# One SBUF array of 514 numbers per tile, split into two arrays of 256 and 258

## The chip, the cores and the metric

The kernel runs on one core of a Trainium2 chip. The metric is the time of one execution on the device, in microseconds (us). Matrix products run on TensorE (PE in the profile, its weight loads PEld), the rest on VectorE (DVE), ScalarE (ACT), GpSimd (POOL) and the DMA queues, which SyncE (SP) and ACT issue.

## What is computed

Two graph layers on 8192 nodes with 256 features. `adj` is a dense 8192 x 8192 float32 matrix, mostly zeros.

```python
h = jnp.maximum(_layernorm(x), 0.0)
x = x + relu(adj @ (max(sign(h), 0) @ sign(weight).T))          # layer 1
h = jnp.maximum(_layernorm(x), 0.0)
head = (adj > 0); head = head / max(sqrt(sum(head * head, -1)), 1e-12)
inc = adj + head
x = x + (inc @ h) / sum(inc, -1)                                  # layer 2
```

## The kernel before

Rows of `adj` are taken in 16 groups of 512. Within a group the 8192 columns are taken in 32 batches of two tiles of 128, so a batch is a 128 x 1024 block of numbers, 4 KB in each partition. Batches come into `adj` (8 slots), and every number is split into a rounded part (`hi`, type float32r, 4 slots) and the left-over part (`lo`, 4 slots); TensorE multiplies both and adds the products in PSUM.

The kernel has a short start (the products `sign` x `sign`, written to SBUF as "xw"), then a first pass over all 16 groups (layer 1), then a second pass over them (layer 2).

**First pass** (`batch1`, lines 694 and 700). The weights are pieces of `hi` or `lo`, the moving operand is one tile of xw with two columns of ones behind it: 258 columns. A batch has 8 matmuls with `hi`, then 8 with `lo`. While group g runs, ACT and DVE finish group g-1: they make `h`, its rounded part (`h_high`, line 289) and the left-over part (`h_low`, line 549), which goes to DRAM (`hlo_scratch`). In the last group and at the start of the second pass the left-over parts are loaded back, eight tiles at a time, over the places of xw that are done with (`load_h_lo`, line 315).

**Second pass** (`batch2`, lines 748 and 754). Here the weights are pieces of 128 columns of a tile's `h`, two rounded and two left-over ones, and the moving operand is half a batch of `hi` or `lo`, 512 columns. A batch has 8 matmuls with `hi` (per tile: first half rounded, first half left-over, second half rounded, second half left-over) and then 4 with `lo` (rounded ones only). The moving data come from DVE (`make_inc`, lines 593 and 605), ACT (the rounding, line 373) and POOL (the left-over part, line 253). Once in a group the 8 transposes of `turn_back` (line 763) stand between two batches.

All order is written out by hand; engines meet by semaphores alone. The array that the change touches is `feats`, the first array in SBUF, of 64 tiles with 514 numbers each: 256 rounded features, then 256 numbers that are xw in the first pass and the left-over parts in the second, then two ones. A tile takes 2056 bytes of each partition. Behind it stand `adj` (32768 bytes), `hi` and `lo` (16384 bytes each).

Of the kernel before, what the change touches and what calls it, by code (L numbers as in the profile page):

```python
# [21 lines left out]
F32 = mybir.dt.float32  # L22
F32R = mybir.dt.float32r
# [4 lines left out]
P = 128  # L28
TILES = 4
GW = TILES * P  # L30
JB = 2
BATCH = JB * GW
SLOTS = 8
PARTS = 4
# [7 lines left out]
def two_layers(nc, x, x_t, adj_p, w_t, out):  # L42
    N, D = x.shape
    KD = D // P
    J = N // P
    G = N // GW
    NB = J // JB
    K1 = G * NB
    LOADS = NB // SLOTS
    ROW = 2 * D + 2  # L50
    assert D == 2 * P and G % XTS == 0 and NB == 32 and NB % SLOTS == 0 and TILES * D == BATCH

    x1_dram = nc.dram_tensor("x1_scratch", [N, D], F32, kind="Internal").ap()
# [5 lines left out]
    hlo_v = hlo_dram.rearrange("(t p) d -> p t d", p=P)  # L59
# [5 lines left out]
    with ExitStack() as ctx:  # L65
        def sb(name, shape, dt=F32):
            return ctx.enter_context(nc.sbuf_tensor(name, shape, dt))

        def sem(name):
            return ctx.enter_context(nc.semaphore(name))  # L70

        feats = sb("feats", [P, J, ROW], F32R)
        adj = sb("adj_ring", [P, SLOTS, BATCH])
        hi = sb("hi_ring", [P, PARTS, BATCH], F32R)
        lo = sb("lo_ring", [P, PARTS, BATCH], F32R)
        inc = sb("inc_ring", [P, INCS, BATCH])
        xg = sb("x_group", [P, 2, TILES, D])
        h = sb("h_group", [P, TILES, D])
        hlo = sb("h_lo", [P, TILES, D], F32R)
# [19 lines left out]
        deg2 = sb("degree2", [P, TILES])  # L99
        ps = ctx.enter_context(nc.psum_tensor("ps", [P, 8, 512], F32))  # L100

        masks = inc[:, 0, :].bitcast(U8).rearrange("p (s e) -> p s e", s=MASKS)
        counts = inc[:, 1, 0:GW].bitcast(U8).rearrange("p (s e) -> p s e", s=2)
        folded = inc[:, 1, GW:GW + GW // 2].bitcast(BF16)
# [8 lines left out]
        consts = sem("consts")  # L113
# [34 lines left out]
        hlo_in = sem("hlo_in")  # L148
# [12 lines left out]
        def xw_banks(q):  # L161
            return ps[:, 2 + 2 * q:4 + 2 * q, :]

        def acc1(q, t, a, b):
            return ps[:, 4 * q + t, a:b]
# [9 lines left out]
        def acc2_t(q, f):  # L175
            return ps[:, 4 + 2 * q + f, :]
# [60 lines left out]
        @block.gpsimd  # L237
        def _(pool):
            nc.gpsimd.memset(avg[:], 1.0 / D).then_inc(consts, 1)
            nc.gpsimd.memset(ones[:], 1.0).then_inc(consts, 1)  # L240
            nc.gpsimd.memset(feats[:, :, 2 * D:ROW].bitcast(F32), 1.0).then_inc(consts, 1)
            nc.gpsimd.memset(deg[:], 0.0).then_inc(parts_free, PARTS)
            nc.gpsimd.memset(deg2[:], 0.0).then_inc(acc_free, 2)
            nc.gpsimd.memset(ncol[:], 0.0).then_inc(consts, 1)
            nc.gpsimd.memset(eye[:], 1.0).then_inc(eye_ones, 1)
            pool.wait_ge(eye_ones, 1)
            nc.gpsimd.affine_select(eye[:], eye[:], [[-1, P]], ALU.is_equal, 0.0, base=0,
                                    channel_multiplier=1).then_inc(consts, 1)

            for n in range(0, K1 // PARTS):  # L250
                for s in range(PARTS):
                    pool.wait_ge(hi_ready, K1 + PARTS * n + s + 1)
                    nc.gpsimd.tensor_tensor(lo[:, s, :], inc[:, s % INCS, :], hi[:, s, :].bitcast(F32),  # L253
                                            ALU.subtract).then_inc(lo_ready, 1)

        @block.scalar
        def _(act):
# [3 lines left out]
            for i in range(0, G // 2):  # L261
                for q in range(2):
                    act.wait_ge(xw_ready, 2 * i + q + 1)
                    nc.scalar.activation(feats[:, bass.ds((2 * i + q) * TILES, TILES), D:2 * D],  # L264
                                         xw_banks(q).rearrange("p b (t d) -> p (b t) d", d=D),
                                         ACT.Copy).then_inc(xw_stored, 1)

# [18 lines left out]

            def h_high(c, q):
                act.wait_ge(h_ready, TILES * (c + 1))
                nc.scalar.activation(feats[:, bass.ds(c * TILES, TILES), 0:D], h[:],
                                     ACT.Copy).then_inc(hhi_ready, 1)  # L290
                act.wait_ge(x1_ready, c + 1)
                act.dma_start(x1_v[:, bass.ds(c * TILES, TILES), :], xg[:, q, :, :]).then_inc(x1_stored, 16)
# [17 lines left out]
            def load_h_lo(m):  # L310
                tiles = slice(8 * m, min(8 * m + 8, J - TILES))
                act.wait_ge(hlo_stored, 16 * min(2 * m + 2, G - 1))
                if m:
                    act.wait_ge(hlo_in, 16 * m)
                act.dma_start(feats[:, tiles, D:2 * D].bitcast(F32), hlo_v[:, tiles, :]).then_inc(hlo_in, 16)

            def group1(g, q, chain=True, first_chain=False, last=False):
                c, cq = g - 1, 1 - q
                for b in range(NB):
                    split1(g, b)  # L320
                    if chain:
                        if b == 13:
                            take_roots(c)
                        if b in (18, 20, 22, 24):
                            take_h(c, cq, (b - 18) // 2)
                        if b == 23:
                            store_norms(c, cq, first=first_chain)
                        if b == 26:
                            h_high(c, cq)
                        if b == 30:  # L330
                            store_h_lo(c)
                    if last and b % 4 == 3 and b > 4:
                        load_h_lo(b // 4 - 1)
                if chain and not last:
                    act.wait_ge(x1_stored, 16 * g)
                    load_x(g + 1, cq)
# [92 lines left out]
        def _(dve):  # L429
# [114 lines left out]
            def h_low(c, first=False, straight=False):  # L544
                dve.wait_ge(hhi_ready, c + 1)
                if not (first or straight):
                    dve.wait_ge(hlo_stored, 16 * c)
                to = feats[:, (G - 1) * TILES:, D:2 * D] if straight else hlo[:]
                nc.vector.tensor_tensor(to, h[:], feats[:, bass.ds(c * TILES, TILES), 0:D].bitcast(F32),
                                        ALU.subtract).then_inc(hlo_ready, 1)  # L550

            def group1(g, q, chain=True, first_chain=False):
# [94 lines left out]
        def _(pe):  # L647
            mm = nc.tensor.matmul
# [39 lines left out]
            def batch1(g, b, q):  # L688
                k = g * NB + b
                pe.wait_ge(hi_ready, k + 1)  # L690
                for j in range(JB):
                    for t in range(TILES):
                        at = j * GW + t * P
                        mm(acc1(q, t, 0, D + 2), hi[:, b % PARTS, at:at + P], feats[:, JB * b + j, D:ROW],  # L694
                           start=b == 0 and j == 0, stop=False, skip_group_check=True)
                pe.wait_ge(lo_ready, k + 1)
                for j in range(JB):
                    for t in range(TILES):
                        at = j * GW + t * P
                        ins = mm(acc1(q, t, 0, D + 2), lo[:, b % PARTS, at:at + P], feats[:, JB * b + j, D:ROW],  # L700
                                 start=False, stop=False, skip_group_check=True)
                ins.then_inc(parts_free, 1)

# [30 lines left out]
            def batch2(g, b, q, first=False):  # L734
                k = g * NB + b
                if first:
                    if b % 2 == 0:
                        pe.wait_ge(hhi_ready, b // 2 + 1)
                    if b % 4 == 0:
                        pe.wait_ge(hlo_in, 16 * (b // 4 + 1))  # L740
                    if b == NB - 2:
                        pe.wait_ge(hlo_ready, G)
                pe.wait_ge(hi_ready, K1 + k + 1)
                for j in range(JB):
                    for f in range(KD):
                        for part in range(2):
                            at = part * D + f * P
                            mm(acc2_t(q, f), feats[:, JB * b + j, at:at + P],  # L748
                               hi[:, b % PARTS, j * GW:(j + 1) * GW],
                               start=b == 0 and j == 0 and part == 0, stop=False, skip_group_check=True)  # L750
                pe.wait_ge(lo_ready, K1 + k + 1)
                for j in range(JB):
                    for f in range(KD):
                        ins = mm(acc2_t(q, f), feats[:, JB * b + j, f * P:(f + 1) * P],  # L754
                                 lo[:, b % PARTS, j * GW:(j + 1) * GW], start=False, stop=False,
                                 skip_group_check=True)
                ins.then_inc(parts_free, 1)
# [47 lines left out]
```

## Time and profile before

| | us |
|---|---|
| three runs | 2517.74, 2514.98, 2519.15 (median 2517.74) |
| the profiled execution, its own time | 2516.7 |
| its span, first to last instruction | 2515.0 |
| start, until the first matmul of the first pass | 56.3 |
| TensorE's granted clock, share of full speed over the span | 0.995 |

The profile is one execution. A matmul's duration in it is longer than the step from one matmul to the next, since matmuls overlap; a change of its duration can still be compared with a change of the step.

### The profile page before, as it was taken

Reading aid. Unit: us, or ns where it says so; the run is one execution under the profiler, and the core shown is the slowest. Engines: PE = TensorE matmul, PEld = TensorE weight load, DVE = VectorE, ACT = ScalarE, POOL = GpSimd, SP = SyncE. Lnnn points to the kernel's source line nnn. Section 1 sums busy time; section 2 is a strip of 40 time slices with the busy share of each in tenths; the row PEclk is TensorE's granted clock in tenths of the full one; section 3 lists DMA queues with packets and bytes.
Section 4 is the critical chain, followed back from the end, with each engine's and each line's share of the span. In section 5 each row is a group of like instructions: output and inputs, shape, how many; then the busy total and the mean of one; then the engine's idle time right before and its main releaser. Section 6 shows DMA issues by size and latency. Waiting matters only on the chain.

```text
span 2515.0 us, 40086 instructions
## 1 busy us (share of the span) xinstructions
PE 2483.3 (99%) x14736; PEld 2186.1 (87%) x14736; DVE 2258.6 (90%) x3648; ACT 1502.7 (60%) x1571; POOL 1234.4 (49%) x524
## 2 busy tenths in 40 slices
PE   8999999999999999899999999999999999999999
PEld 4999999999999999878888888888888888888887
DVE  4899999999999999799899898888898989988996
ACT  4899999999999999634334334334333333333333
POOL 0000000000000000179888888888888888888886
PEclk9999999999999999999999999999999999999999
DMA  7888888888888889956666566566656656656662
GB/s 238 283 289 306 299 299 299 298 297 297 299 297 300 296 301 315 341 182 222 199 197 206 192 208 203 193 212 199 208 198 200 208 187 207 209 193 211 195 201 85
DMA packets 204229, 601.66 MB, mean 239 GB/s; under 512 B 18368, under 2 KB 66816, under 8 KB 204032
## 3 DMA queue, kind: packets, MB, share of 16 engines
q1 hardware_dynamic: 152080, 545.59, 65.1%
q10 hardware_dynamic: 51952, 53.52, 6.6%
q8 instruction: 115, 1.88, 0.3%
q14 instruction: 82, 0.67, 0.1%
HBM read 574.36 MB, written 24.67 MB: 238 GB/s over the span
## 4 chain that ended last, share of the span: by engine, by line
PE 95%; DMA 2%; DVE 1%; issue 1%; ACT 1%; POOL 0%; ACTq 0%; DVEq 0%; SPq 0%
PE ps L748 37%; PE ps L694 19%; PE ps L700 19%; PE ps L754 18%; DMA feats<-hlo_scratch 1%; PE ps L653 1%; PE ps L763 1%; PE ps L663 1%; DVE inc_ring L605 0%; DVE ps L593 0%; ACT hi_ring L271 0%; ACT inc_ring L275 0%; DMA inc_ring<-x_t 0%; DMA x_group<-x 0%; POOL lo_ring L253 0%
## 5 line engine op out<-in xcount | busy, mean ns | idle before, releaser
L253 POOL TENSOR_TENSOR lo_ring<-inc_ring,hi_ring 128x1024 fp32r<-128x1024 f32 x512 | 1233.2, 2410 | 1265.1 <-ACT hi_ring L373 1261.7
L373 ACT ACTIVATE hi_ring<-inc_ring 128x1024 fp32r<-128x1024 f32 x512 | 543.6, 1062 | 877.9 <-PE ps L754 691.9
L748 PE MATMUL ps<-hi_ring,feats 128*128 128x512 f32 x4096 | 1037.6, 395 | 6.5 <-ACT hi_ring L373 5.0
L748 PEld LDWEIGHTS ps<-hi_ring,feats 128*128 128x128 f32 x4096 | 769.3, 188 | 189.4 <-issue 4.1
L605 DVE TENSOR_TENSOR inc_ring<-adj_ring,ps 128x512 f32<-128x512 f32 x1024 | 657.6, 684 | 111.5 <-POOL lo_ring L253 110.5
L456 DVE TENSOR_TENSOR lo_ring<-adj_ring,hi_ring 128x1024 fp32r<-128x1024 f32 x512 | 623.6, 1221 | 70.2 <-ACT hi_ring L271 68.3
L593 DVE SCALAR_TENSOR_TENSOR ps<-adj_ring,ps 128x512 f32<-128x512 f32 x1024 | 659.1, 690 | 0.0
L694 PE MATMUL ps<-feats,hi_ring 128*128 128x258 f32 x4096 | 580.4, 285 | 11.7 <-ACT hi_ring L271 11.7
L271 ACT ACTIVATE hi_ring<-adj_ring 128x1024 fp32r<-128x1024 f32 x512 | 537.6, 1054 | 84.6 <-PE ps L700 60.2
L700 PE MATMUL ps<-feats,lo_ring 128*128 128x258 f32 x4096 | 577.5, 284 | 0.0
L754 PE MATMUL ps<-lo_ring,feats 128*128 128x512 f32 x2048 | 558.6, 395 | 1.2 <-POOL lo_ring L253 1.2
L694 PEld LDWEIGHTS ps<-feats,hi_ring 128*128 128x128 f32 x4096 | 529.7, 190 | 12.3 <-ACT hi_ring L271 6.2
L700 PEld LDWEIGHTS ps<-feats,lo_ring 128*128 128x128 f32 x4096 | 529.3, 190 | 0.0
L754 PEld LDWEIGHTS ps<-lo_ring,feats 128*128 128x128 f32 x2048 | 385.2, 188 | 91.4 <-POOL lo_ring L253 2.9
L275 ACT ACTIVATE inc_ring<-adj_ring 128x1024 uint8<-128x1024 f32 x384 | 399.7, 1041 | 0.0
L473 DVE TENSOR_TENSOR inc_ring<-inc_ring 128x512 uint16<-128x512 uint16 x496 | 208.1, 419 | 0.1
L453 DVE TENSOR_SCALAR inc_ring<-adj_ring 128x1024 uint8<-128x1024 f32 x112 | 77.0, 688 | 0.0
L612 DVE SCALAR_TENSOR_TENSOR x_group<-ps,inv_degree,x_group 128x256 f32<-128x256 f32 x64 | 26.6, 477 | 36.9 <-PE ps L763 36.9
L284 ACT ACTIVATE h_group<-x_group,ln_shift,inv_root 128x256 f32<-128x256 f32 x64 | 37.6, 587 | 0.0
L264 ACT ACTIVATE feats<-ps 128x1024 fp32r<-128x1024 f32 x16 | 16.4, 1025 | 31.0 <-PE ps L663 31.0
L436 DVE TENSOR_TENSOR h_group<-inc_ring,ps 128x1024 bf16<-128x1024 f32 x8 | 9.8, 1221 | 18.9 <-PE ps L653 18.9
L501 DVE BATCH_NORM_STATS2 bn_parts<-x_group 128x6 f32<-128x256 f32 x64 | 24.0, 418 | 0.0
(52 smaller groups left out, 294.6 us busy)
## 6 DMA issues: line engine op xcount, KB each, us to landing
adj_ring<-adj_packed SPq DMA_DIRECT2D x1024, 512.0 KB, 4.3
x_group<-x ACTq DMA_DIRECT2D x16, 512.0 KB, 7.4
x_scratch<-x_group ACTq DMA_DIRECT2D x16, 512.0 KB, 6.3
x_group<-x_scratch ACTq DMA_DIRECT2D x16, 512.0 KB, 5.0
out<-x_group ACTq DMA_DIRECT2D x16, 512.0 KB, 5.3
hlo_scratch<-h_lo ACTq DMA_DIRECT2D x15, 512.0 KB, 4.9
feats<-hlo_scratch ACTq DMA_DIRECT2D x7, 1024.0 KB, 10.0
inc_ring<-x_t SPq DMA_DIRECT2D x8, 512.0 KB, 3.9
```

The source lines that it names most:

```text
L253: nc.gpsimd.tensor_tensor(lo[:, s, :], inc[:, s % INCS, :], hi[:, s, :].bitcast(F32), ALU.subtract).then_inc(lo_ready, 1)
L271: nc.scalar.activation(hi[:, b % PARTS, :], adj[:, b % SLOTS, :], ACT.Copy).then_inc(hi_ready, 1)
L275: nc.scalar.activation(masks[:, b % MASKS, :], adj[:, b % SLOTS, :], ACT.Sign).then_inc(act_masked, 1)
L373: nc.scalar.activation(hi[:, b % PARTS, :], inc[:, b % INCS, :], ACT.Copy).then_inc(hi_ready, 1)
L456: nc.vector.tensor_tensor(lo[:, b % PARTS, :], adj[:, b % SLOTS, :], hi[:, b % PARTS, :].bitcast(F32), ALU.subtract).then_inc(lo_ready, 1)
L473: nc.vector.tensor_tensor(total, total, masks[:, b % MASKS, :].bitcast(U16), ALU.add).then_inc(counted, 1)
L593: nc.vector.scalar_tensor_tensor(out=u_ps[:, j, :], in0=adj[:, b % SLOTS, tiles[j]], scalar=0.0, in1=norm_ps(q), op0=ALU.is_gt, op1=ALU.mu ...
L605: nc.vector.tensor_tensor(inc[:, b % INCS, tiles[j]], adj[:, b % SLOTS, tiles[j]], u_ps[:, j, :], ALU.add).then_inc(inc_ready, 1)
L694: mm(acc1(q, t, 0, D + 2), hi[:, b % PARTS, at:at + P], feats[:, JB * b + j, D:ROW], start=b == 0 and j == 0, stop=False, skip_group_check ...
L700: ins = mm(acc1(q, t, 0, D + 2), lo[:, b % PARTS, at:at + P], feats[:, JB * b + j, D:ROW], start=False, stop=False, skip_group_check=True)
L748: mm(acc2_t(q, f), feats[:, JB * b + j, at:at + P], hi[:, b % PARTS, j * GW:(j + 1) * GW], start=b == 0 and j == 0 and part == 0, stop=Fal ...
L754: ins = mm(acc2_t(q, f), feats[:, JB * b + j, f * P:(f + 1) * P], lo[:, b % PARTS, j * GW:(j + 1) * GW], start=False, stop=False, skip_gro ...
```

## The change

`feats` is replaced by two arrays. `hhi` holds the rounded features, 256 numbers (1024 bytes) a tile. `xw` holds the products and their two ones, 258 numbers (1032 bytes) a tile. The left-over parts get no room of their own: `h_rest` is a second view of the first 64 x 256 numbers of `xw`, packed at 1024 bytes a tile, so tile j of `h_rest` lies over xw tiles of number j or lower. The two arrays together are as large as `feats` (64 x 2056 = 64 x 1024 + 64 x 1032 = 131584 bytes), so all that stands behind them stays where it was.

```diff
-        feats = sb("feats", [P, J, ROW], F32R)
+        hhi = sb("h_high", [P, J, D], F32R)
+        xw = sb("xw_and_ones", [P, J, D + 2], F32R)
...
+        h_rest = xw[:].rearrange("p j e -> p (j e)")[:, 0:J * D].rearrange("p (j d) -> p j d", d=D)
...
-            nc.gpsimd.memset(feats[:, :, 2 * D:ROW].bitcast(F32), 1.0).then_inc(consts, 1)
+            nc.gpsimd.memset(xw[:, :, D:D + 2].bitcast(F32), 1.0).then_inc(consts, 1)
...
-                    nc.scalar.activation(feats[:, bass.ds((2 * i + q) * TILES, TILES), D:2 * D],
+                    nc.scalar.activation(xw[:, bass.ds((2 * i + q) * TILES, TILES), 0:D],
...
-                nc.scalar.activation(feats[:, bass.ds(c * TILES, TILES), 0:D], h[:],
+                nc.scalar.activation(hhi[:, bass.ds(c * TILES, TILES), :], h[:],
...
-                act.dma_start(feats[:, tiles, D:2 * D].bitcast(F32), hlo_v[:, tiles, :]).then_inc(hlo_in, 16)
+                act.dma_start(h_rest[:, tiles, :].bitcast(F32), hlo_v[:, tiles, :]).then_inc(hlo_in, 16)
...
-                to = feats[:, (G - 1) * TILES:, D:2 * D] if straight else hlo[:]
-                nc.vector.tensor_tensor(to, h[:], feats[:, bass.ds(c * TILES, TILES), 0:D].bitcast(F32),
+                to = h_rest[:, (G - 1) * TILES:, :] if straight else hlo[:]
+                nc.vector.tensor_tensor(to, h[:], hhi[:, bass.ds(c * TILES, TILES), :].bitcast(F32),
...
-                        mm(acc1(q, t, 0, D + 2), hi[:, b % PARTS, at:at + P], feats[:, JB * b + j, D:ROW],
+                        mm(acc1(q, t, 0, D + 2), hi[:, b % PARTS, at:at + P], xw[:, JB * b + j, :],
...
-                        for part in range(2):
-                            at = part * D + f * P
-                            mm(acc2_t(q, f), feats[:, JB * b + j, at:at + P],
+                        for part in (hhi, h_rest):
+                            mm(acc2_t(q, f), part[:, JB * b + j, f * P:(f + 1) * P],
                                hi[:, b % PARTS, j * GW:(j + 1) * GW],
-                               start=b == 0 and j == 0 and part == 0, stop=False, skip_group_check=True)
+                               start=b == 0 and j == 0 and part is hhi, stop=False, skip_group_check=True)
...
-                        ins = mm(acc2_t(q, f), feats[:, JB * b + j, f * P:(f + 1) * P],
+                        ins = mm(acc2_t(q, f), hhi[:, JB * b + j, f * P:(f + 1) * P],
```

No instruction is added, removed or moved on any engine, and every wait stays; only addresses change. A batch of the second pass is on TensorE the same twelve matmuls in the same order; its eight `hi` matmuls now take their weights from `hhi` and from `h_rest` in turn, its four `lo` matmuls from `hhi`. The DMA that loads the left-over parts has the same rows of 256 numbers, as many as before, with another step between them at its target.

## Rows read from the trace of the kernel before

**Rows 1.** The page: the span, busy time by engine, the chain that ended last.

```profile
span 2515.0 us, 40086 instructions
...
PE 2483.3 (99%) x14736; PEld 2186.1 (87%) x14736; DVE 2258.6 (90%) x3648; ACT 1502.7 (60%) x1571; POOL 1234.4 (49%) x524
...
PE ps L748 37%; PE ps L694 19%; PE ps L700 19%; PE ps L754 18%; DMA feats<-hlo_scratch 1%; PE ps L653 1%; PE ps L763 1%; PE ps L663 1%; DVE inc_ring L605 0%; DVE ps L593 0%; ACT hi_ring L271 0%; ACT inc_ring L275 0%; DMA inc_ring<-x_t 0%; DMA x_group<-x 0%; POOL lo_ring L253 0%
```

**Rows 2.** Busy time by stretch (start, first pass, its end, second pass).

```profile
core 0: us, PE busy (x) PEld busy (x) DVE busy (x) ACT busy (x) POOL busy (x), PEclk, DMA share, GB/s
0.00:56.00 56.00, 44.36 (x192) 24.36 (x192) 19.54 (x16) 19.17 (x19) 1.23 (x12) 0.99 0.71 240
56.00:994.00 938.00, 937.66 (x7838) 936.92 (x7839) 883.61 (x1419) 870.58 (x954) 0.00 (x0) 1.00 0.88 297
994.00:1057.00 63.00, 56.36 (x436) 55.81 (x434) 49.59 (x84) 44.82 (x51) 0.00 (x0) 0.92 0.96 345
1057.00:1157.00 100.00, 93.13 (x386) 73.09 (x387) 99.50 (x162) 40.12 (x43) 83.16 (x35) 0.98 0.64 213
...
1606.23:2506.00 899.77, 899.77 (x3919) 729.75 (x3918) 799.81 (x1305) 350.10 (x336) 764.92 (x318) 1.00 0.60 194
```

**Rows 3.** Groups of instructions, both passes: busy us, mean ns | idle before.

```profile
L748 PE MATMUL ps<-hi_ring,feats 128*128 128x512 f32 x4096 | 1037.6, 395 | 6.5 <-ACT hi_ring L373 5.0 <-DVE sums L496 1.4
L694 PE MATMUL ps<-feats,hi_ring 128*128 128x258 f32 x4096 | 580.4, 285 | 11.7 <-ACT hi_ring L271 11.7
L700 PE MATMUL ps<-feats,lo_ring 128*128 128x258 f32 x4096 | 577.5, 284 | 0.0
L754 PE MATMUL ps<-lo_ring,feats 128*128 128x512 f32 x2048 | 558.6, 395 | 1.2 <-POOL lo_ring L253 1.2
```

**Rows 4.** TensorE in order of time, second pass: start us, us.

```profile
1516.99 2.00 PE L748 MATMUL ps<-hi_ring,feats 128*128 128x512 f32 x8
1518.82 1.08 PE L754 MATMUL ps<-lo_ring,feats 128*128 128x512 f32 x4
1519.75 2.02 PE L748 MATMUL ps<-hi_ring,feats 128*128 128x512 f32 x8
1521.60 1.09 PE L754 MATMUL ps<-lo_ring,feats 128*128 128x512 f32 x4
...
1528.11 1.04 PE L763 MATMUL ps<-identity,h_group 128*128 128x128 f32 x8
1528.90 2.12 PE L748 MATMUL ps<-hi_ring,feats 128*128 128x512 f32 x8
...
1607.04 1.30 PE L748 MATMUL ps<-hi_ring,feats 128*128 128x512 f32 x5
```

**Rows 5.** Second-pass matmuls by weight tile: 0, 32; 16, 48; 16's first; 1.

```profile
L748 PE MATMUL ps<-hi_ring,feats 128*128 128x512 f32 x4 | 1.1, 390 | 0.0
...
L748 PE MATMUL ps<-hi_ring,feats 128*128 128x512 f32 x3 | 0.8, 389 | 0.0
...
L748 PE MATMUL ps<-hi_ring,feats 128*128 128x512 f32 x4 | 1.1, 397 | 0.0
...
L748 PE MATMUL ps<-hi_ring,feats 128*128 128x512 f32 x3 | 0.9, 397 | 0.0
...
L748 PE MATMUL ps<-hi_ring,feats 128*128 128x512 f32 x1 | 0.4, 404 | 0.0
...
L748 PE MATMUL ps<-hi_ring,feats 128*128 128x512 f32 x4 | 1.1, 393 | 0.0
```

**Rows 6.** The `lo` matmuls of weight tile 0 in one group, then a group's.

```profile
L754 PE MATMUL ps<-lo_ring,feats 128*128 128x512 f32 x2 | 0.6, 392 | 0.0
...
L754 PE MATMUL ps<-lo_ring,feats 128*128 128x512 f32 x125 | 34.2, 394 | 0.0
```

**Rows 7.** One group of the second pass (1516.95 to 1606.1 us), DVE and POOL.

```profile
L593 DVE SCALAR_TENSOR_TENSOR ps<-adj_ring,ps 128x512 f32<-128x512 f32 x64 | 41.2, 690 | 0.0
L605 DVE TENSOR_TENSOR inc_ring<-adj_ring,ps 128x512 f32<-128x512 f32 x64 | 41.1, 684 | 7.6 <-POOL lo_ring L253 7.5
L612 DVE SCALAR_TENSOR_TENSOR x_group<-ps,inv_degree,x_group 128x256 f32<-128x256 f32 x4 | 1.7, 478 | 1.5 <-PE ps L763 1.5
...
L253 POOL TENSOR_TENSOR lo_ring<-inc_ring,hi_ring 128x1024 fp32r<-128x1024 f32 x33 | 79.4, 2408 | 13.4 <-ACT hi_ring L373 13.3
```

**Rows 8.** ACT and DVE instructions that read or write `feats`, and their like.

```profile
L549 DVE TENSOR_TENSOR h_lo<-h_group,feats 128x1024 fp32r<-128x1024 f32 x15 | 18.3, 1219 | 0.0
L289 ACT ACTIVATE feats<-h_group 128x1024 fp32r<-128x1024 f32 x16 | 16.8, 1047 | 0.0
L264 ACT ACTIVATE feats<-ps 128x1024 fp32r<-128x1024 f32 x16 | 16.4, 1025 | 31.0 <-PE ps L663 31.0
L379 ACT ACTIVATE h_group<-ps 128x1024 f32<-128x1024 f32 x16 | 16.2, 1012 | 10.0 <-PE ps L754 10.0
...
L549 DVE TENSOR_TENSOR feats<-h_group,feats 128x1024 fp32r<-128x1024 f32 x1 | 2.2, 2244 | 0.0
```

**Rows 9.** DMA issues: KB each, median us to landing; then ACT's wait for them.

```profile
x_group<-x_scratch ACTq DMA_DIRECT2D x16, 512.0 KB, 5.0
feats<-hlo_scratch ACTq DMA_DIRECT2D x7, 1024.0 KB, 10.0
...
ACT hi_ring L271 <- DMA feats<-hlo_scratch: 11.9, 3, 6.3
```

More of the change, by code:

```diff
@@ L49, in two_layers @@
     LOADS = NB // SLOTS
-    ROW = 2 * D + 2
     assert D == 2 * P and G % XTS == 0 and NB == 32 and NB % SLOTS == 0 and TILES * D == BATCH
@@ L699, in batch1 @@
                         at = j * GW + t * P
-                        ins = mm(acc1(q, t, 0, D + 2), lo[:, b % PARTS, at:at + P], feats[:, JB * b + j, D:ROW],
+                        ins = mm(acc1(q, t, 0, D + 2), lo[:, b % PARTS, at:at + P], xw[:, JB * b + j, :],
                                  start=False, stop=False, skip_group_check=True)
```

## The prediction

> **What bounds the kernel now.** I read the page first: TensorE is busy 99% of the span, and the chain that ended last lies almost wholly on its four matmul lines, 748 and 754 (second pass) and 694 and 700 (first) [rows 1]. A busy TensorE is not one at its peak, so I went on to the stretches. From 56 to 994 us, and again from 1606 to 2506 us, the time with a matmul in flight is the time of the stretch within half a microsecond; only the start, the last group of the first pass (994 to 1057 us) and the first group of the second (1057 to 1157 us) have holes, and in that last one DVE is busy for 99.50 of 100 us [rows 2]. So outside those three places nothing counts but the step from one matmul to the next.
>
> Then the timeline. A group of the second pass starts at 1516.99 us and the next at 1607.04, 90.05 us later; its 8 transposes take 1528.90 - 1528.11 = 0.79 us [rows 4]. That leaves 89.26 us for 32 x 12 = 384 matmuls: 232.4 ns a step. The change touches nothing but addresses, so it pays only if this step, or the first pass's, depends on where an operand lies.
>
> **Does it?** I looked at the matmuls of single weight tiles. Tile j's weights start 2056j bytes into `feats`, plus 0, 512, 1024 or 1536. Now 2056 = 8 x 256 + 8, so in stretches of 256 bytes all four pieces of tile j start at place 8j, and tile 32 (65792 = 257 x 256 bytes further on) is back at tile 0's place. `hi` starts 131584 + 32768 bytes behind `feats`, which is 642 x 256, and its slots and halves are multiples of 2048: the moving operand always stands at tile 0's place.
>
> The rows: the four `hi` matmuls of tile 0 take 390 ns each, three of tile 32's 389; those of tile 16, half a stretch away, take 397, and of tile 48 again 397 [rows 5]. The mean over all 4096 is 395 [rows 3]. Shape, engine, and slot of `hi` are the same in all four cases (batches 0, 8, 16, 24 use slot 0). So the step does depend on the place of the weights within 256 bytes, by several nanoseconds, and the best of the places shown is the one where weights and moving operand coincide. It is no smooth rule: tile 1 takes 393 and the first matmul of tile 16 alone takes 404 [rows 5]. The step is seen to change with the duration: the hi matmuls of batch 0 (tiles 0 and 1) take 1518.82 - 1516.99 = 1.83 us, those of batch 1 1521.60 - 1519.75 = 1.85 [rows 4].
>
> Two pages of the Trainium skill speak against an effect, or for another. "TensorE: Matmul & The Clock Gate", in its Part 2 on what happens when a matmul is issued, says that the moving operand and the weight load have independent read ports and that loading the next weights takes no read bandwidth from the running matmul; by that the sum is 0, and the rows (390 against 397) disagree. "SBUF — State Buffer", in its section on Door 1, says that reads go in lines of 16 bytes and that each crossing costs; by that odd tiles, which start 8 bytes into a line, would be slow and all even ones alike, but tile 16 (397) is slower than tile 1 (393).
>
> **The change part by part.**
>
> *Second pass, weights.* Now tile j's pieces start at 1024j + 512f in `hhi` and at 65536 + 1024j + 512f in `h_rest`: multiples of 256 all. Every weight load of the second pass stands where tile 0's stands now. I therefore price every matmul by tile 0's rows.
> - Eight `hi` matmuls a batch: 390 - 395 = -5 ns each [rows 3, 5], -40 ns.
> - Four `lo` matmuls: tile 0's two take 392 [rows 6], the group's 394: -2 ns. But these two stand between loads of tile 1, so they show less than an unbroken row of such loads would. Bounds -2 and -5; I take the middle, -3.5, so -14 ns.
> - Sum -54 ns a batch. In groups 1 to 15, 480 batches, TensorE never waits: -25.9 us. In group 0 DVE sets the pace (99.50 of 100 us [rows 2]): 0.
>
> Bounds of this term: if `lo` shows no more than -2, -48 ns and -23.0 us; if all twelve go by the 389 of tile 32, -6 each, -72 ns and -34.6 us.
>
> *Can the others follow?* 54 ns x 32 = 1.7 us a group. DVE idles 7.5 us a group for POOL and 1.5 for the transposes, POOL idles 13.3 us for ACT [rows 7]. Both can give 1.7 us; neither becomes the bound before some 7 us a group.
>
> *First pass.* The moving operand, xw, started at 1024 + 2056j and now starts at 65536 + 1032j. In 256 bytes both are at 8j. The weights come from `hi` and `lo`, which stay. So lines 694 (285 ns) and 700 (284 ns [rows 3]) keep their times, tile by tile: 0. If line 694 and its twin moved at all, each ns of the 8192 steps would be 8.2 us; no row gives a reason in either direction.
>
> *ACT and DVE on the new arrays.* Runs of 1024 bytes become one run of 4096 in `hhi`. ACT writes 1024 numbers to `feats` in 1025 ns and to the unbroken `turned` in 1012 [rows 8]: at most 13 ns x 16, hidden in the start behind the products or between batches. DVE's subtraction reads `feats` with gaps at 1219 ns [rows 8], off the path in the first pass; its one slow piece (2244 ns) stands in DVE-bound group 0 and gains nothing that a row shows. 0.
>
> *The load of the left-over parts.* ACT waits 11.9 us for it in the last group of the first pass [rows 9], and this does reach TensorE: 56.36 of 63 us busy there [rows 2]. Its target is now unbroken, 8192 bytes a partition. But its source still comes in rows of 1024 bytes, and the load of x1, whose target is already unbroken and whose source is of the same form, takes 5.0 us for 512 KB, the rate of 10.0 for 1024 [rows 9]. 0; at most the 11.9 us of that wait would go, if landing became much quicker.
>
> **Sum.** 2516.7 - 25.9 = 2490.8 for the profiled execution; the median of the runs is 1.0 above that, so 2491.8, say 2492.
>
> **The rivals.**
> 1. *The place does not carry over: no change.* Tile 0's matmuls are few and come between tiles at other places; the differences between tiles may be a train of small collisions that evens out at any fixed place. For it: tile 1, 8 bytes off, already shows 393, and tile 0's `lo` only 392. Against it: 390 and 389 at both tiles of that place. The time is 2517.7. The page on TensorE, with its independent ports, would give this too.
> 2. *The fixed place is a bad one: slower.* Before, weights and columns meet at a place that shifts by 8 bytes a tile, and the mean is what the kernel pays. After, every load meets the stream in one and the same way, from two arrays 65536 bytes apart in turn instead of 1024. If that settles in a collision, all twelve matmuls pay it. At tile 16's rate it is +2 ns x 12 x 480 = +11.5 us, 2529; at its worst single matmul (404), +9 x 12 x 480 = +51.8 us, 2570. It decides as soon as the new mean lies above 395. Against it: the place itself is tile 0's, the cheapest shown.
> 3. *DVE or POOL becomes the bound*, which cuts the gain: from 7 us a group on, so not before -105 us in sum. Not counted.
> 4. *The load of the left-over parts gets quicker*, on top: up to -11.9 us, 2480 with the sum above. One in twenty, inside the forecast's low tail.
>
> **How the numbers follow.** Forecast (a gain by the place, 2483 to 2510, the lower end by -34.6 us, the upper by an effect of which a quarter is left): 0.55, as two tiles at one place agree, but few matmuls stand behind it. Rival 1: 0.28. Rival 2: 0.17, mild form as likely as strong. About 0.2% (5 us) is what measurement tells from no change. Faster 0.55, same 0.28, slower 0.17. The range runs from 2483 to 2525: it holds the forecast and no change, and leaves out most of rival 2 and rival 4. The forecast's own range is 2483 to 2510.
>
> **What the profile will show.** If right: in the second pass all tiles alike, lines 748 and 754 with means near 390 and 390.5; a group in 88.3 us instead of 90.05; lines 694 and 700 at 285 and 284 as before; the waits for the left-over load as before, and group 0 still about 100 us. Rival 1: 395 remains, perhaps with less spread. Rival 2: a mean over 395 in lines 748 and 754, first pass unchanged. What would make me wrong altogether is a first pass that moves: then the place in 256 bytes is not what counts.

## The result and the profile after

The changed kernel takes 2482.26 us (median of four runs, 2479.34 to 2484.03) against 2517.77 for the kernel before (four runs, 2514.98 to 2519.15): ratio 0.9859, 95% interval 0.9842 to 0.9876. That is 35.5 us less; the forecast was 2492, a gain of 26, and its range ended at 2483, 0.74 us above the result.

The page of the profiled execution (its own time 2481.91) answers [rows 1]: span, busy time by engine, and the chain that ended last.

```profile
span 2480.2 us, 40086 instructions
...
PE 2447.4 (99%) x14736; PEld 2181.5 (88%) x14736; DVE 2258.7 (91%) x3648; ACT 1502.2 (61%) x1571; POOL 1234.5 (50%) x524
...
PE ps L748 37%; PE ps L695 19%; PE ps L701 19%; PE ps L754 18%; DMA xw_and_ones<-hlo_scratch 2%; PE ps L654 1%; PE ps L763 1%; DMA inc_ring<-x_t 0%; PE ps L664 0%; DVE ps L594 0%; DVE inc_ring L606 0%; ACT hi_ring L272 0%; DMA x_group<-x 0%; ACT inc_ring L276 0%; DVE h_group L437 0%
```

Only TensorE's busy time fell, by 35.9 us; DVE, ACT and POOL did the same work in the same time. The first pass stands one line later than before, at 695 and 701. The stretches, as in [rows 2]:

```profile
56.00:994.00 938.00, 937.76 (x7852) 937.10 (x7853) 885.27 (x1422) 870.85 (x954) 0.00 (x0) 1.00 0.88 298
994.00:1057.00 63.00, 54.54 (x425) 53.07 (x424) 50.38 (x85) 44.30 (x50) 1.64 (x1) 0.94 1.00 355
1057.00:1157.00 100.00, 94.51 (x399) 76.18 (x398) 99.54 (x162) 41.27 (x44) 83.63 (x36) 0.97 0.62 206
1593.20:2472.00 878.80, 878.80 (x3918) 728.44 (x3917) 799.02 (x1304) 350.09 (x336) 764.23 (x318) 1.00 0.62 199
```

The second pass still has a matmul in flight all the time at the full granted clock, so its matmuls themselves are quicker. The groups of instructions show where, beside [rows 3]:

```profile
L748 PE MATMUL ps<-hi_ring,h_high 128*128 128x512 f32 x2048 | 800.1, 391 | 10.2 <-DVE sums L497 5.4 <-ACT hi_ring L374 4.8
L748 PE MATMUL ps<-hi_ring,xw_and_ones 128*128 128x512 f32 x2048 | 798.3, 390 | 0.0
L695 PE MATMUL ps<-xw_and_ones,hi_ring 128*128 128x258 f32 x4096 | 579.4, 284 | 8.7 <-ACT hi_ring L272 8.7
L701 PE MATMUL ps<-xw_and_ones,lo_ring 128*128 128x258 f32 x4096 | 574.8, 283 | 0.1
L754 PE MATMUL ps<-lo_ring,h_high 128*128 128x512 f32 x2048 | 549.0, 390 | 0.7 <-POOL lo_ring L254 0.7
```

Lines 748 and 754 went from 395 to 390 or 391 ns; the first pass moved by 1 ns (its step by 0.1, from 119.9 to 119.8). The timeline of one group, beside [rows 4], shows how:

```profile
1505.23 0.39 PE L748 MATMUL ps<-hi_ring,h_high 128*128 128x512 f32 x1
1505.46 0.39 PE L748 MATMUL ps<-hi_ring,xw_and_ones 128*128 128x512 f32 x1
1505.69 0.39 PE L748 MATMUL ps<-hi_ring,h_high 128*128 128x512 f32 x1
1505.91 0.39 PE L748 MATMUL ps<-hi_ring,xw_and_ones 128*128 128x512 f32 x1
1506.14 0.39 PE L748 MATMUL ps<-hi_ring,h_high 128*128 128x512 f32 x1
...
1507.05 1.07 PE L754 MATMUL ps<-lo_ring,h_high 128*128 128x512 f32 x4
1507.95 0.39 PE L748 MATMUL ps<-hi_ring,h_high 128*128 128x512 f32 x1
...
1516.12 1.04 PE L763 MATMUL ps<-identity,h_group 128*128 128x128 f32 x8
1516.91 0.47 PE L748 MATMUL ps<-hi_ring,h_high 128*128 128x512 f32 x1
...
1593.20 0.39 PE L748 MATMUL ps<-hi_ring,h_high 128*128 128x512 f32 x1
```

The steps are even: 0.23, 0.23, 0.22, 0.23. The group takes 1593.20 - 1505.23 = 87.97 us instead of 90.05; without the transposes (0.79 us) that is 227.0 ns a step, before 232.4.

So of 34.8 us of span, 31.4 lie in groups 1 to 15 of the second pass, 2.1 each: group 1 starts at 1153.44 us instead of 1156.82, and the span ends at 2480.2 instead of 2515.0. Of the other 3.4, 2.2 lie ahead of the second pass, which now starts at 1055.45 us instead of 1057.64, and 1.2 in its first group.

### The profile page after: what moved, and what is told of

It reads as the page before. It is cut to its first block, busy times and chain, and to the rows that moved or that the text cites. A ratio compares the mean times of both kernels' runs of the same rounds, so it can differ in the third digit from the quotient of the medians.

```text
span 2480.2 us, 40086 instructions
## 1 busy us (share of the span) xinstructions
PE 2447.4 (99%) x14736; PEld 2181.5 (88%) x14736; DVE 2258.7 (91%) x3648; ACT 1502.2 (61%) x1571; POOL 1234.5 (50%) x524
## 4 chain that ended last, share of the span: by engine, by line
PE 95%; DMA 3%; DVE 1%; issue 1%; ACT 1%; POOL 0%; ACTq 0%; DVEq 0%; SPq 0%
PE ps L748 37%; PE ps L695 19%; PE ps L701 19%; PE ps L754 18%; DMA xw_and_ones<-hlo_scratch 2%; PE ps L654 1%; PE ps L763 1%; DMA inc_ring<-x_t 0%; PE ps L664 0%; DVE ps L594 0%; DVE inc_ring L606 0%; ACT hi_ring L272 0%; DMA x_group<-x 0%; ACT inc_ring L276 0%; DVE h_group L437 0%
## 5 line engine op out<-in xcount | busy, mean ns | idle before, releaser
L748 PE MATMUL ps<-hi_ring,h_high 128*128 128x512 f32 x2048 | 800.1, 391 | 10.2 <-DVE sums L497 5.4
L748 PE MATMUL ps<-hi_ring,xw_and_ones 128*128 128x512 f32 x2048 | 798.3, 390 | 0.0
L695 PE MATMUL ps<-xw_and_ones,hi_ring 128*128 128x258 f32 x4096 | 579.4, 284 | 8.7 <-ACT hi_ring L272 8.7
L701 PE MATMUL ps<-xw_and_ones,lo_ring 128*128 128x258 f32 x4096 | 574.8, 283 | 0.1
L754 PE MATMUL ps<-lo_ring,h_high 128*128 128x512 f32 x2048 | 549.0, 390 | 0.7 <-POOL lo_ring L254 0.7
L695 PEld LDWEIGHTS ps<-xw_and_ones,hi_ring 128*128 128x128 f32 x4096 | 528.1, 190 | 9.5 <-issue 6.0
L701 PEld LDWEIGHTS ps<-xw_and_ones,lo_ring 128*128 128x128 f32 x4096 | 526.9, 190 | 0.6 <-DVE lo_ring L457 0.5
L748 PEld LDWEIGHTS ps<-hi_ring,h_high 128*128 128x128 f32 x2048 | 385.2, 188 | 91.1 <-DVE sums L497 5.5
L754 PEld LDWEIGHTS ps<-lo_ring,h_high 128*128 128x128 f32 x2048 | 385.2, 188 | 81.9 <-POOL lo_ring L254 1.8
L748 PEld LDWEIGHTS ps<-hi_ring,xw_and_ones 128*128 128x128 f32 x2048 | 385.3, 188 | 79.6
L454 DVE TENSOR_SCALAR inc_ring<-adj_ring 128x1024 uint8<-128x1024 f32 x112 | 77.3, 690 | 0.0
```

Of the source, the lines that this page charges most:

```text
L695: mm(acc1(q, t, 0, D + 2), hi[:, b % PARTS, at:at + P], xw[:, JB * b + j, :], start=b == 0 and j == 0, stop=False, skip_group_check=True)
L748: mm(acc2_t(q, f), part[:, JB * b + j, f * P:(f + 1) * P], hi[:, b % PARTS, j * GW:(j + 1) * GW], start=b == 0 and j == 0 and part is hhi, ...
L754: ins = mm(acc2_t(q, f), hhi[:, JB * b + j, f * P:(f + 1) * P], lo[:, b % PARTS, j * GW:(j + 1) * GW], start=False, stop=False, skip_group ...
```

## The experiments

Two questions. What property of the addresses makes the step shorter: that the weights stand at the moving operand's place (theory A), that the place stays the same from tile to tile (B), or the weights' own alignment (C)? And which half of the change carries it? In the tables a step is the mean time from one matmul's start to the next one's, over the named group and without the few steps in which TensorE waited; so read, before has 232.2 ns (`hi` 232.4, `lo` 231.9) and after 226.7 or 226.8 for both. A place is a start address within stretches of 256 bytes, counted from the start of the rounded weights' array; a distance is the rings' place less the weights' place.

**e1, e2: the rings moved, a group at a time.** `hi` and `lo` get 256 bytes more room, and each group of the second pass has its own start in them, on all engines. The first pass takes the start of group 0.

```diff
+PLACES = [240, 240, 224, 208, ...]
...
-        hi = sb("hi_ring", [P, PARTS, BATCH], F32R)
+        hi_flat = sb("hi_ring", [P, PARTS * BATCH + 64], F32R)
...
+        def slot(ring, g, b, a=0, e=BATCH):
+            at = PLACES[g] // 4 + b % PARTS * BATCH
+            return ring[:, at + a:at + e]
```

> The changed kernel, but in group g of the second pass the rings hi and lo start a number of bytes later than in the group before it was: 240 in groups 0 and 1, then 224, 208 and so on by 16 down to 16 in group 15. The weights stay where the change put them. So each group shows the step of TensorE at one fixed distance between the places of weights and moving operand in 256 bytes. Theory A (coincidence): the step is least where the two places coincide; at 16 to 240 bytes apart groups take more than the 87.9 us of the changed kernel, up to 91 us, most at 128, total 2500 to 2530. Theory B (constancy): only a place that shifts from tile to tile costs; every group takes 87.9 us, total 2482. Theory C (the weights' own place, whatever the moving operand's): as B here, 87.9 us in each group.

> The same with distances of 60 bytes in groups 0 and 1, then 56, 52 and so on by 4 down to 4 in group 15. Theory A: a slope from near 87.9 us at 4 bytes to more at 60, with a step at multiples of 8 or 16 if reads go in such units. Theory B and C: 87.9 us everywhere; if the moving operand's own start within 16 bytes mattered, the groups at 48, 32 and 16 would differ from their neighbours.

Measured, 2523.80 and 2520.73 us in one run each, a run of the kernel before beside them 2519.24. Steps in ns by distance in bytes, groups 1 to 15:

| e1: distance | 240 | 224 | 208 | 192 | 176 | 160 | 144 | 128 | 112 | 96 | 80 | 64 | 48 | 32 | 16 |
|---|---|---|---|---|---|---|---|---|---|---|---|---|---|---|---|
| step | 236.7 | 233.3 | 234.1 | 233.3 | 233.3 | 234.3 | 233.3 | 232.4 | 231.1 | 233.3 | 231.1 | 228.9 | 233.3 | 233.3 | 231.7 |

| e2: distance | 60 | 56 | 52 | 48 | 44 | 40 | 36 | 32 | 28 | 24 | 20 | 16 | 12 | 8 | 4 |
|---|---|---|---|---|---|---|---|---|---|---|---|---|---|---|---|
| step | 227.8 | 232.6 | 233.5 | 232.9 | 230.0 | 233.7 | 234.9 | 233.3 | 227.8 | 233.4 | 236.7 | 231.6 | 228.9 | 232.3 | 237.2 |

The groups of instructions of e2 in group 1 (60 bytes), then in group 15 (4 bytes), where lines 754 and 760 are the changed kernel's 748 and 754:

```profile
L754 PE MATMUL ps<-hi_ring,h_high 128*128 128x512 f32 x125 | 48.7, 390 | 0.0
L760 PE MATMUL ps<-lo_ring,h_high 128*128 128x512 f32 x124 | 33.2, 388 | 0.0
...
L754 PE MATMUL ps<-hi_ring,h_high 128*128 128x512 f32 x123 | 49.4, 401 | 0.0
L760 PE MATMUL ps<-lo_ring,h_high 128*128 128x512 f32 x122 | 33.9, 399 | 0.0
```

B falls: at one fixed place each, groups differ by up to 10 ns a step, and most are slower than before's shifting mean of 232.2. C in its plain form falls too, since the weights never moved. A's smooth slope is not there either: 60 and 28 are cheap, 4 and 20 dear. Of A this much is left so far: none of these distances is as cheap as 0 (226.7). What repeats between the two kernels (16, 32, 48) agrees within 0.4 ns.

**e3: weights 8 bytes on.** Both weight arrays start 8 bytes later, rings swept as before.

```diff
-        hhi = sb("h_high", [P, J, D], F32R)
+        hhi_flat = sb("h_high", [P, J * D + 8], F32R)
+        hhi = hhi_flat[:, 2:2 + J * D].rearrange("p (j d) -> p j d", d=D)
...
-        h_rest = xw[:].rearrange("p j e -> p (j e)")[:, 0:J * D].rearrange("p (j d) -> p j d", d=D)
+        h_rest = xw[:].rearrange("p j e -> p (j e)")[:, 2:2 + J * D].rearrange("p (j d) -> p j d", d=D)
```

> All weights of the second pass stand 8 bytes further on (no longer at a multiple of 16), and the rings start, measured from the weights' place in 256 bytes, at +16 (groups 0 and 1), +12, +8, +4, 0 (group 5), -4, -8, -16, -24, -40, -64, -96, -128, -160 and -192 bytes. Theory A: least time where the distance is 0, 87.9 us in group 5, although weights and columns are both 8 bytes off a multiple of 16. Theory B: 87.9 us everywhere. Theory C: all groups slow, 90 us, the one at distance 0 too.

Measured 2521.12 us. Steps by distance: +16 230.2, +12 237.7, +8 233.1, +4 228.4, 0 232.7, -4 239.8, -8 230.7, -16 235.0, -24 231.4, -40 233.3, -64 230.2, -96 233.3, -128 239.9, -160 236.6, -192 231.0. The groups of instructions at distance 0, where lines 755 and 761 are the changed kernel's 748 and 754:

```profile
L755 PE MATMUL ps<-hi_ring,h_high 128*128 128x512 f32 x126 | 49.9, 396 | 0.0
L755 PE MATMUL ps<-hi_ring,xw_and_ones 128*128 128x512 f32 x125 | 49.2, 393 | 0.0
L761 PE MATMUL ps<-lo_ring,h_high 128*128 128x512 f32 x125 | 34.4, 396 | 0.0
```

Theory A is refuted: where both operands stand 8 bytes off, coincidence gives 232.7, not 226.7. C's number fails as well (228.4 at +4). What carries over from e2 is the moving operand's own start: 12 bytes past a multiple of 16 (here +4) is cheap again, 4 bytes past one (here -4 and +12) dear again.

**e8: everything 32 bytes on.** An unused array of 32 bytes ahead of `hhi`; rings swept as in e2, with 0 in group 15.

> Everything in SBUF from the weights on stands 32 bytes further on, and the rings are swept as in the second sweep (60, 60, 56, 52 and so on down to 8, then 0 in the last group). If only the two places against each other count, each group repeats the step of the second sweep at the same distance (28: 227.8, 20: 236.7, 0: 226.7). If the places count for themselves, the steps differ, and distance 0 need not be the cheapest.

Measured 2514.94 us. Groups 1 to 14 repeat e2 within a hundredth of a nanosecond (at 28 bytes 227.84 in both, at 20 bytes 236.66 in both), and distance 0 has 226.7. So 32 bytes in common change nothing, while e3 shows that 8 in common do.

**e7: 12 bytes past a multiple of 16.**

> The changed kernel with the rings again swept by group, now by distances that are 12 bytes past a multiple of 16 (252 in groups 0 and 1, 236, 220 and so on to 76 in group 12), then 64, 32 and 0 as repeats. Theory F (after the first sweeps: what counts is the moving operand's start within 16 bytes, 12 cheap and 4 dear): all of 252 to 76 between 227 and 230 ns a step. Theory G (an irregular function of the place in 256 bytes): they scatter from 227 to 237 like the multiples of 16. The repeats: 228.9, 233.3 and 226.7 ns.

Measured 2501.74 us. Steps at 252, 236, 220 and on down to 76: 228.9, 228.5, 230.1, 231.1, 230.0, 230.1, 228.9, 231.1, 230.6, 227.8, 233.2, 229.0; then 64 with 228.9, 32 with 233.3, 0 with 226.8. The repeats agree. F is right as a tendency only: the 16 distances of this kind (with e2's) have a mean of 229.6, the 16 multiples of 16 one of 232.5. But the first scatter from 227.8 to 233.2 and the second from 226.7 to 236.7; such scatter is what G expected.

**e5, e6: one half undone each.** In e5 `h_rest` is `xw[:, :, 0:D]`, at 1032 bytes a tile; in e6 `hhi` has 258 numbers a tile.

```diff
-        h_rest = xw[:].rearrange("p j e -> p (j e)")[:, 0:J * D].rearrange("p (j d) -> p j d", d=D)
+        h_rest = xw[:, :, 0:D]
```

> One part of the change undone: the left-over parts are not packed, each lies at the start of its xw tile, 1032 bytes a tile, so its place in 256 bytes shifts by 8 from tile to tile as before. The rounded features stay at 1024. Theory A (step set by the two places, and every load counts alike): 4 of 12 loads shift, a third of the loss comes back, 88.6 us a group, total about 2492. Theory D (a load at a shifting place spoils its neighbours too, since on the hi part every second load is a left-over one): two thirds or more, 89.3 us or more, total 2503 or more. Theory E (the packed left-over parts carry nothing): 87.9 us, 2482.

> The other part undone: the rounded features at 1032 bytes a tile, the left-over parts packed at 1024. Theory A: 8 of 12 loads shift, two thirds of the loss come back, 89.3 us a group, total about 2504. Theory D: nearly all of it, 89.9 us or more, about 2513. Theory E (the left-over parts alone carry it): 87.9 us.

Measured against the kernel before: e5 0.9964 (0.9953 to 0.9976), 2508.67 us; e6 0.9980 (0.9970 to 0.9990), 2511.98. A group takes 89.57 and 89.83 us. The gains are 9 and 6 us; the two halves do not add up to 35. The groups of instructions of e5 in one group:

```profile
L748 PE MATMUL ps<-hi_ring,h_high 128*128 128x512 f32 x126 | 49.7, 395 | 0.0
L748 PE MATMUL ps<-hi_ring,xw_and_ones 128*128 128x512 f32 x125 | 49.2, 394 | 0.0
L754 PE MATMUL ps<-lo_ring,h_high 128*128 128x512 f32 x124 | 33.5, 391 | 0.0
```

A third of the loads shifts, yet all `hi` matmuls are back at 394 or 395, and their step at 231.8 ns. Had each load counted alone, as A has it, half of them shifting would give the mean of before and after, 229.6. The `lo` ones, whose weights are all packed, keep a duration of 391, but their step is 229.3 and not 226.7. That is D's pattern: a load at a shifting place costs the steps of its neighbours too, even those of the `lo` part behind it. D's number for e5, two thirds of the loss or more, is met as well (1.60 of 2.08 us a group). For e6 D's 89.9 us is missed narrowly (89.83, which is 1.86 of 2.08). A's numbers (88.6 and 89.3) are too small in both. The groups of instructions of e6 in one group:

```profile
L748 PE MATMUL ps<-hi_ring,h_high 128*128 128x512 f32 x125 | 49.2, 394 | 0.0
L748 PE MATMUL ps<-hi_ring,xw_and_ones 128*128 128x512 f32 x124 | 48.9, 394 | 0.0
L754 PE MATMUL ps<-lo_ring,h_high 128*128 128x512 f32 x124 | 33.8, 394 | 0.0
```

**e11: two fixed places.** The packed left-over parts start 64 bytes into `xw`, the rings are swept.

> The changed kernel with the packed left-over parts 64 bytes on, so that rounded and left-over weights each keep one place but not the same, and the rings swept by group (128 down to 0; group 15 has 0). Theory L (what pays is that every load has a fixed place): group 15 near 227 ns. Theory M (what pays is that all loads stand at the same place as the moving operand): group 15 at 230 or more.

Measured 2507.94 us. Group 15 has 229.0 ns: its `lo` matmuls, with all weights at place 0, 226.9; its `hi` matmuls, with weights at 0 and 64 in turn, 230.0. Its groups of instructions:

```profile
L754 PE MATMUL ps<-hi_ring,h_high 128*128 128x512 f32 x127 | 49.8, 392 | 0.0
L754 PE MATMUL ps<-hi_ring,xw_and_ones 128*128 128x512 f32 x126 | 49.6, 394 | 0.0
L760 PE MATMUL ps<-lo_ring,h_high 128*128 128x512 f32 x125 | 33.6, 390 | 0.0
```

So a fixed place for each load is not enough, and L is out. M's 230 is met by the `hi` matmuls, not by the group. Which places they are is what matters: from the left-over weights the ring stands 192 bytes on here, for which e1 has 233.3, and 230.0 is the mean of that and of 226.7. In the other groups of e11 whose two distances e1, e2 and e7 have, this mean is off by up to some 2.6 ns, so it is no rule either.

**e10: other places for the weights.** 4, 8 and 12 bytes on by batch, rings swept: 45 pairs.

> The changed kernel with the weights of the second pass 4 bytes on in batches 0 to 11, 8 in batches 12 to 19 and 12 in batches 20 to 31, and the rings swept by group. From e3: weights 8 on gave 227.9 to 239.9 ns. Theory J (a place below that of the change exists): at least one of the 45 pairs of places runs under 226 ns a step. Theory K (places 0 and 0, both at a multiple of 128 bytes, are the cheapest there are): none does.

Measured 2515.97 us; steps from 226.7 to 239.6. (The least group of e3 has 228.4; the expectation's 227.9 is that of its `hi` matmuls alone.) Three pairs reach 226.7 (weights 4 on and ring 16; weights 12 on and ring 16 or 64), none is below. So K is right in that no pair tried is cheaper, though the change's pair is not the only one at that value; nothing here points to a quicker version of the second pass. The tendency by the moving operand's start shows again at these three places of the weights: rings 12 bytes past a multiple of 16 have a mean of 229.6 (15 pairs), multiples of 16 one of 231.0 (18 pairs), 4 past one of 237.1 (6 pairs).

**e4, e9: does the first pass feel the places?** xw at 1280 bytes a tile, 48 tiles used; in e9 the rings, here the weights, are swept by group as well.

```diff
...
+        xw_even = xw[:].rearrange("p j e -> p (j e)")[:, 0:51 * 320].rearrange("p (j e) -> p j e", e=320)
...
-                        mm(acc1(q, t, 0, D + 2), hi[:, b % PARTS, at:at + P], xw[:, JB * b + j, :],
+                        mm(acc1(q, t, 0, D + 2), hi[:, b % PARTS, at:at + P], xw_even[:, min(JB * b + j, 47), 0:D + 2],
...
```

> The first pass with its moving operand at one fixed place: xw tiles at 1280 bytes each (5 x 256), so that every matmul of lines 695 and 701 reads at the same place as its weights. There is room for 51 such tiles only, so tiles 48 to 63 are left out and tile 47 is read in their stead; layer 1 is then another sum, the work in time is the same. Now a group of the first pass takes 61.5 us, 120 ns a step. Theory A and theory B: the first pass has the same loss and gives it back, 114 to 117 ns a step, 58.5 to 60 us a group, total 2430 to 2460. Theory C: the moving operand's place does not matter, 61.5 us, total 2482.

> As e4_first_even (first pass with xw tiles at 1280 bytes, tiles 48 to 63 left out and tile 47 read in their stead, so layer 1 is another sum), and the rings hi and lo, which are the weights here, are swept by group of the first pass: 252, 240, 236, 224, 192, 160, 128, 108, 96, 64, 60, 44, 28, 16, 12, 4 bytes. The second pass stays at distance 0. Theory H (the first pass has cheap places too, only not 0): some groups fall under 119 ns a step, down to 115, others rise to 124. Theory I (the first pass is bound by something else, such as its weight loads, and does not feel the places): 120 ns in all 16 groups.

Measured: e4 2489.38 us, 120.0 ns a step at distance 0 (120.3 to 120.8 in the first four groups), against 119.8 in the changed kernel: a fixed place gives nothing by itself, so the expectation of A and B fails and the step is C's. e9 2485.96 us, steps by group: 252 120.0, 240 116.7, 236 126.5, 224 120.0, 192 118.7, 160 120.0, 128 122.2, 108 120.8, 96 120.0, 64 120.8, 60 120.1, 44 119.1, 28 120.0, 16 122.9, 12 116.7, 4 121.5. H holds: the first pass does feel the places (its dearest group is even above H's 124), and that e4 came out as C had it was the accident of a middling pair. The groups of instructions of e9 at 240, then at 236 bytes (line 704 is the first pass's `hi` line):

```profile
L704 PE MATMUL ps<-xw_and_ones,hi_ring 128*128 128x258 f32 x251 | 34.6, 280 | 0.0
...
L704 PE MATMUL ps<-xw_and_ones,hi_ring 128*128 128x258 f32 x252 | 37.2, 290 | 0.0
```

By an estimate from these steps, at 116.7 the first pass would give back (119.8 - 116.7) x 8192 = 25 us. That takes 64 tiles of 1280 bytes, for which the room of xw is too small; a whole kernel of that form was not built.

## Why the prediction came out as it did

The direction, the place and the mechanism as far as it was priced were right: the step depends on where weights and moving operand stand in 256 bytes, the change puts every weight load of the second pass at tile 0's place, and all tiles then run as tile 0's `hi` matmuls did. The trace of before bears out the 256 bytes beyond the two pairs of tiles that were read: for 30 of its 32 pairs of tiles j and j + 32 the mean `hi` steps agree within 0.1 ns. What failed is the size. The gain was put too small by 9.7 us, and the range missed by 0.74 us, less than the runs of one kernel differ among themselves (4.7 us). Between the two profiled executions the gain is 34.8 us instead of 25.9: 5.5 us of the difference are the second pass's term, 3.4 us were priced at 0.

**The mis-sized term is the second pass's.** "Sum -54 ns a batch ... -25.9 us" should have read -65 ns and -31.4 us, which lies within the bounds that were given for this term. The `hi` term took -5 ns from durations (390 against 395). The durations did fall by 5.1 ns, but the steps by 5.6 (232.4 to 226.8): 45 ns a batch instead of 40. The `lo` term took -3.5, the middle of -2 and -5, from two matmuls between loads of another tile; the `lo` steps fell from 231.9 to 226.7 ns, 20.6 a batch instead of 14. e5 shows why such a neighbour misleads: a load at another place costs the steps beside it, and there too `lo` matmuls with all weights at place 0 stand at 229.3, as tile 0's did before (229.3). The step itself, read from the starts of single matmuls, would have been the better row than the duration. In the group of [rows 4] whose first matmul starts at 1516.99 us, the fifth `hi` matmul, tile 1's first, starts at 1517.90:

```profile
1517.90 0.86 PE L748 MATMUL ps<-hi_ring,feats 128*128 128x512 f32 x3
```

That is 0.91 us for tile 0's four steps, and over groups 1 to 15 a mean of 227.1 ns, with tile 32's the least of all 64 tiles: 5.3 ns under the mean `hi` step of before.

**The rest, 3.4 us, was priced at 0.** 1.2 of it lie in group 0 of the second pass, although DVE is as busy there as before (99.54 of 100 us). 2.2 lie ahead of the second pass. Most of that comes before the load of the left-over parts: the last group of the first pass begins 1.7 us earlier (982.13 instead of 983.82 us), 0.9 of it by the first pass's step, which fell from 119.88 to 119.76 ns in groups 1 to 14 (in e5 and e6 as well). The last group itself is only 0.5 us shorter (73.3 instead of 73.8), although ACT waits 9.7 us instead of 11.9 [rows 9] in it; and the first matmul of the second pass now waits 5.42 us for DVE instead of 1.45. That matmul before and after, then ACT's wait after:

```profile
1057.64 0.74 PE L748 MATMUL ps<-hi_ring,feats 128*128 128x512 f32 x2 [1.45 <-DVE sums L496]
...
1055.45 0.79 PE L748 MATMUL ps<-hi_ring,h_high 128*128 128x512 f32 x1 [5.42 <-DVE sums L497]
...
ACT hi_ring L272 <- DMA xw_and_ones<-hlo_scratch: 9.7, 4, 3.1
```

Whether packing shortens the load is not settled: ACT's wait for it is 12.7 us in e5, unpacked, and 6.0 in e6, packed, but the last group of the first pass takes 74.4 us in e5 and from 71.6 to 77.3 in the packed kernels of this study. Why the first pass's step and group 0 fell is open. The bound of -34.6 was the matmul term's alone, and the range had no room for both; that is how its lower end came to lie above the result.

**Rival 1** (the place does not carry over) is out: lines 748 and 754 fell to 390 and 391 ns throughout. **Rival 2** (a bad fixed place) named a real danger: with the rings 4 bytes further on the same change gives 237.2 ns (e2), 5 above before. "The cheapest shown" was the right reason, but the sentence that it is the place "where weights and moving operand coincide" is not the rule: at 8 bytes off both (e3) coincidence gives 232.7. **Rival 3** did not come about: DVE still idles 5.5 us a group for POOL (7.5 before [rows 7]), so it gave 2 us and kept the rest. **The first pass** nearly kept its time (284 and 283 ns against 285 and 284 [rows 3]), though not because it is deaf to places: its operand kept its places, and e9 shows a spread of 10 ns.

The Trainium skill, in "TensorE: Matmul & The Clock Gate" (Part 2), has a weight load take no read bandwidth from the running matmul. By that alone the place of the weights would not matter; here the step runs from 226.7 to 239.9 ns by the places of weights and stream, so it is not the whole account. Whether the load takes bandwidth no run here shows. The Trainium skill, in "SBUF — State Buffer" (Door 1), has lines of 16 bytes, with a penalty for each new line. A dependence on the start within 16 bytes does show (12 past cheap, 4 past dear, for the moving operand), but not the one that counting lines would give: both touch as many, and 12 past is cheaper in the mean (229.6) than the multiples of 16 (232.5), which touch one less.

What stays open is the cause inside the chip: why a pair of places has its value. Beyond the tendency by the moving operand's start within 16 bytes, no rule was found that gives the tables.

## What to carry to other kernels

When a stream of matmuls has no waits left, look at single operands: compare the step over tiles whose weights start at different places, and if it differs, give all of them the place of the cheapest. With a stride of 2056 bytes, no multiple of 256, this kernel paid the mean over the places. A fixed place can be better or worse than that mean, so it must be measured: 4 bytes decided here between the best step seen and one 5 ns above the mean. Give the place to all loads of a stretch; either half of the change alone brought about a quarter of the gain or less. All this was seen with float32r operands and a new weight load for every matmul; other kinds were not tried.

## What was not expected of the hardware

The step of a 512-column float32r matmul ran from 226.7 to 239.9 ns, and that of a 258-column one from 116.7 to 126.5, by the operands' addresses alone, with the granted clock at 1.00 and no wait. At 14 distances the value repeats within a hundredth of a nanosecond in two kernels (e2 and e8), so moving all arrays by 32 bytes leaves it; moving weights and ring together by 8 does not (e3). 226.7 ns is the least of 40 distances with the weights in their place and of 60 further pairs in e3 and e10.
